# A decoder block on eight cores: the softmax maxima turned by one product and added by 32-row-tile products, the halves of a softmax joined, and the loads issued in stages

### What does this kernel compute?

```python
att = jnp.einsum('bhqd,bhkd->bhqk', q, k) * (1.0 / np.sqrt(hs))
att = jnp.where(causal, att, jnp.float32(-jnp.inf))
att = jax.nn.softmax(att, axis=-1)
y = jnp.einsum('bhqk,bhkd->bhqd', att, v)
...
```

### What was edited?

The negated maxima are written with a stride of 8 into a zeroed 128x128 tile, in one VectorE instruction over all 16 heads. One product with the identity turns that tile, ScalarE evicts it, and the products that add the maxima now contract over the 32 rows of a head group (mask column times turned maxima) instead of over 64 queries. Exponential and value products (and the decay product of the retention) are one step instead of two. The masks of the turned scores are added just ahead of the turned scores and no longer ahead of the scores. The loads are issued from SyncE alone, in another order, the expert weights in halves, and with waits for earlier loads between them. The mask tables are made with fewer VectorE instructions. The planner's costs are adapted.

```diff
-    for n in range(2):
-        o += [(("mx", l, n), "DVE", 700, [("sc", l, 0)]),
-              (("sub", l, n), "PE", 470, [("mx", l, n)]),
-              (("ex", l, n), "ACT", 620, [("sub", l, n)]),
-              (("pv", l, n), "PE", 470, [("ex", l, n), ("ve", l, 0)] + [("pv", l, 0)] * n)]
-    o += [(("rc", l, 0), "DVE", 1060, [("pv", l, 1)]),
+    o += [(("mx", l, 0), "DVE", 1380, [("sc", l, 0)]),
+          (("mt", l, 0), "PE", 220, [("mx", l, 0)]),
+          (("mte", l, 0), "ACT", 280, [("mt", l, 0)]),
+          (("sub", l, 0), "PE", 500, [("mte", l, 0)]),
+          (("ex", l, 0), "ACT", 1000, [("sub", l, 0)]),
+          (("pv", l, 0), "PE", 950, [("ex", l, 0), ("ve", l, 0)])]
+    o += [(("rc", l, 0), "DVE", 960, [("pv", l, 0)]),
           (("y", l, 0), "DVE", 290, [("rc", l, 0)])]
...
-            for s in streams:
-                sp.dma_start(s.mask_i[:, :], mask_d[s.number].partition_broadcast(128)).then_inc(s.loaded["mask"], 16)
-            for s in streams:
-                sp.dma_start(s.ctxT[:, :], ctxT_d[s.number]).then_inc(s.loaded["ctx"], 16)
+
+            sp.wait_ge(loaded["a0qk"], 16)
+            sp.dma_start(f.ctxT[:, :], ctxT_d[0]).then_inc(f.loaded["ctx"], 16)
+            sp.dma_start(bo[:, :], rows[0:512].rearrange("(n p) -> p n", p=128), allow_slow_non_contiguous=True).then_inc(loaded["bias"], 16)
+            sp.wait_ge(loaded["a0vo"], 16)
             sp.dma_start(sq[:, 4:8, :], squares[:, 4:8, :]).then_inc(loaded["c0"], 16)
+            sp.dma_start(f.mask_i[:, :], mask_d[0].partition_broadcast(128)).then_inc(f.loaded["mask"], 16)
+            sp.wait_ge(g.loaded["xT"], 16)
+            sp.dma_start(g.ctxT[:, :], ctxT_d[1]).then_inc(g.loaded["ctx"], 16)
+            sp.dma_start(g.mask_i[:, :], mask_d[1].partition_broadcast(128)).then_inc(g.loaded["mask"], 16)
+            sp.dma_start(col[:, :], cols).then_inc(loaded["bias"], 16)
             sp.dma_start(wg_sb[:, :], moe_g).then_inc(loaded["moe_g"], 16)
-            sp.dma_start(w1_sb[:, :, :], moe_w1).then_inc(loaded["moe_1"], 16)
-            sp.dma_start(w2_sb[:, :, :], moe_w2).then_inc(loaded["moe_2"], 16)
-            sp.dma_start(sq[:, 8:12, :], squares[:, 8:12, :]).then_inc(loaded["r1"], 16)
+            sp.wait_ge(loaded["c0"], 16)
+            sp.dma_start(w1_sb[:, 0:4, :], moe_w1[:, 0:4, :]).then_inc(loaded["moe_1"], 16)
+            sp.dma_start(w2_sb[:, 0:8, :], moe_w2[:, 0:8, :]).then_inc(loaded["moe_2"], 16)
+            sp.wait_ge(loaded["moe_1"], 16)
+            sp.dma_start(w1_sb[:, 4:8, :], moe_w1[:, 4:8, :]).then_inc(loaded["moe_1"], 16)
+            sp.wait_ge(loaded["moe_2"], 16)
+            sp.dma_start(w2_sb[:, 8:16, :], moe_w2[:, 8:16, :]).then_inc(loaded["moe_2"], 16)
+            sp.wait_ge(loaded["moe_1"], 32)
...
+            sp.dma_start(sq[:, 8:12, :], squares[:, 8:12, :]).then_inc(loaded["r1"], 16)
+            sp.wait_ge(loaded["moe_2"], 32)
             sp.dma_start(sq[:, 12:16, :], squares[:, 12:16, :]).then_inc(loaded["s1"], 16)
             sp.dma_start(sq[:, 16:20, :], squares[:, 16:20, :]).then_inc(loaded["c1"], 16)
-            sp.dma_start(sq[:, 20:21, :], squares[:, 20:21, :]).then_inc(loaded["f1"], 16)
-            sp.dma_start(gw2_sb[:, :, :], gw2r).then_inc(loaded["f1"], 16)
             sp.wait_ge(cleared, 2)
+            a, b = r_at["gb2"]
+            sp.dma_start(gb2c[:, :], rows[a:b].rearrange("(p o) -> p o", o=1), allow_slow_non_contiguous=True).then_inc(loaded["late"], 16)
...
+            sp.wait_ge(loaded["r1"], 16)
+            sp.dma_start(sq[:, 20:21, :], squares[:, 20:21, :]).then_inc(loaded["f1"], 16)
+            sp.dma_start(gw2_sb[:, :, :], gw2r).then_inc(loaded["f1"], 16)
             sp.dma_start(base1[:, :], ff_w1).then_inc(loaded["gen1"], 16)
+            sp.wait_ge(loaded["c1"], 16)
             sp.dma_start(tw1_sb[:, :, :, :], ff_tw1).then_inc(loaded["gen1"], 16)
             sp.dma_start(base2[:, :], ff_w2).then_inc(loaded["gen2"], 16)
+            sp.wait_ge(loaded["gen1"], 32)
             sp.dma_start(tw2_sb[:, :, :, :], ff_tw2).then_inc(loaded["gen2"], 16)
...
-                        causal_mask(s, (3, 0, 2))
+                        causal_mask(s, (3, 0, 2), 0)
...
                         if l == "c0":
-                            key_mask(s, (3, 2))
+                            key_mask(s, (3, 2), 0)
                         elif l in SELF:
-                            causal_mask(s, (1,))
-                        scores(s, s.K if l in SELF else s.Kc, l != "c1").then_inc(s.sem["sc"], 1)
+                            causal_mask(s, (1,), 0)
+                        K = s.K if l in SELF else s.Kc
+                        scores(s, K, l != "c1")
+                        if l == "c0":
+                            key_mask(s, range(4), 1)
+                        elif l in SELF:
+                            causal_mask(s, range(4), 1)
+                        scores_turned(s, K, 256, l != "c1").then_inc(s.sem["sc"], 1)
                     elif name == "sub":
 
-
-                        if due := w.done(s, "mx", l, i):
+                        if due := w.done(s, "mte", l):
+                            pe.wait_ge(s.sem["mte"], due.count)
+                        for j in range(4):
+                            for q in range(GB):
+                                for g in range(4):
+                                    p, t, at = slice(32 * g, 32 * g + 32), slice(SEQ * q, SEQ * q + SEQ), 256 + SEQ * j
+                                    last = mm(ps[t, g, at:at + SEQ], jmask[p, j:j + 1].to_broadcast([32, SEQ]), s.mT[p, t], start=False, stop=True)
+                        last.then_inc(s.sem["sub"], 1)
+                    elif name == "mt":
+                        if due := w.done(s, "mx", l):
                             pe.wait_ge(s.sem["mx"], due.count)
-                        for g in (2 * i, 2 * i + 1):
-                            for j in range(4):
-                                for q in range(GB):
-                                    t, at = slice(SEQ * q, SEQ * q + SEQ), 256 + SEQ * j
-                                    last = mm(ps[t, g, at:at + SEQ], s.mx[t, 4 * g + j:4 * g + j + 1].to_broadcast([SEQ, SEQ]), ident[t, t],
-                                              start=False, stop=True)
-                        last.then_inc(s.sem["sub"], 1)
+                        mm(ps[:, 0, 0:GT], s.mx[:, :], ident[:, :], start=False, stop=True).then_inc(s.sem["mt"], 1)
                     elif name == "pv":
-                        if l == "r1":
-                            if due := w.done(s, "dm", l, i):
-                                pe.wait_ge(s.sem["dm"], due.count)
-                        else:
-                            if due := w.done(s, "ex", l, i):
-                                pe.wait_ge(s.sem["ex"], due.count)
+                        before = "dm" if l == "r1" else "ex"
+                        if due := w.done(s, before, l):
+                            pe.wait_ge(s.sem[before], due.count)
                         if due := w.done(s, "ve", l):
                             pe.wait_ge(s.sem["ve"], due.count)
                         V_ = s.Vc if l in CROSS else s.V
                         for j in range(4):
                             for part in range(1 if l == "r1" else 2):
-                                for g in (2 * i, 2 * i + 1):
+                                for g in range(4):
                                     for q in range(GB):
                                         t = slice(SEQ * q, SEQ * q + SEQ)
                                         lhs = onespad[t, 32 * j:32 * j + 32] if part else V_[t, 160 * g + 32 * j:160 * g + 32 * j + 32]
...
-                        if due := w.done(s, "sub", l, i):
+                        if due := w.done(s, "sub", l):
                             act.wait_ge(s.sem["sub"], due.count)
-                        o = s.PT[:, 8 * i:8 * i + 8, :].rearrange("p (g j) q -> p g (j q)", j=4)
-                        fn(o, ps[:, 2 * i:2 * i + 2, 256:512], ACT.Exp, scale=SCALE).then_inc(s.sem["ex"], 1)
+                        o = s.PT[:, :, :].rearrange("p (g j) q -> p g (j q)", j=4)
+                        fn(o, ps[:, :, 256:512], ACT.Exp, scale=SCALE).then_inc(s.sem["ex"], 1)
+                    elif name == "mte":
+                        if due := w.done(s, "mt", l):
+                            act.wait_ge(s.sem["mt"], due.count)
+                        fn(s.mT[:, :], ps[:, 0, 0:GT], ACT.Copy).then_inc(s.sem["mte"], 1)
...
-                        i4 = ps[:, 2 * i:2 * i + 2, 0:256].rearrange("p g (j k) -> p g j k", k=SEQ)
-                        v.tensor_reduce(s.mx[:, 8 * i:8 * i + 8].rearrange("p (g j) -> p g j", j=4), i4, AX.X, ALU.max, negate=True)\
+                        if l == "a0":
+                            dve.wait_ge(padded, 1)
+                        i4 = ps[:, :, 0:256].rearrange("p g (j k) -> p g j k", k=SEQ)
```

(103 more changed lines are left out.)

18 lines of the change are left out of this document (8 added, 10 removed).

### What did one profiled run look like?

The page is one execution under the profiler, slowest core; times in us unless marked ns, Lnnn a source line. Parts: engine busy times, 40 slices in busy tenths (PEclk is TensorE's granted clock), DMA queues, the critical chain, the costliest instruction groups (busy, mean ns, idle before and its releaser), DMA issues.

```text
span 172.0 us, 6554 instructions; the slowest of 8 cores (163.3 to 172.0 us)
## 1 busy us (share of the span) xinstructions
PE 135.3 (79%) x3031; PEld 108.8 (63%) x3031; DVE 67.8 (39%) x189; ACT 35.1 (20%) x92; POOL 24.6 (14%) x63
## 2 busy tenths in 40 slices
PE   0395764659997859999689799779748999999981
PEld 0374753547876759999568578568736884653540
DVE  7725002051535270387748152532133234343312
ACT  3010211001223144555101303204100240110010
POOL 8400000012009012224301300100001000101001
PEclk9999699785699985899956759999985599999999
DMA  3698899930000000000000000000000000000000
GB/s 49 160 319 260 218 267 303 363 133 6 4 4 4 4 0 4 0 2 2 0 8 0 0 4 4 4 6 4 4 8 0 4 4 0 4 0 15 0 0 15
DMA packets 5461, 9.39 MB, mean 55 GB/s; under 512 B 2481, under 2 KB 4154, under 8 KB 4922
## 3 DMA queue, kind: packets, MB, share of 16 engines
q1 hardware_dynamic: 4746, 8.97, 17.5%
q10 hardware_dynamic: 688, 0.01, 0.2%
HBM read 8.85 MB, written 0.13 MB: 52 GB/s over the span
## 4 chain that ended last, share of the span: by engine, by line
PE 69%; issue 18%; DMA 3%; ACT 3%; DVE 3%; POOL 1%; POOLq 0%; SPq 0%
PE f_ps L522 40%; PE s_ps L522 28%; DMA sq<-in_squares 3%; DVE s_mx L984 1%; PE s_ps L716 1%; ACT s_PT L880 1%; DVE s_rz L989 1%; DVE f_rz L989 1%; DVE f_PT L1112 0%; DVE s_x L1026 0%; POOLq L292 0%; PE f_ps L732 0%; POOL f_rstd L1211 0%; PE f_ps L716 0%; ACT tb1T L898 0%
## 5 line engine op out<-in xcount | busy, mean ns | idle before, releaser
L522 PE MATMUL s_ps<-s_PT,onespad 64*32 64x64 f32 x256 | 8.8, 228 | 5.8 <-issue 5.8
L522 PE MATMUL f_ps<-ident,f_mx 64*64 64x64 f32 x256 | 10.3, 244 | 3.1 <-issue 3.1
L989 DVE RECIPROCAL f_rz<-f_ps 128x128 f32<-128x128 f32 x4 | 3.8, 957 | 21.6 <-PE f_ps L522 21.6
L522 PEld LDWEIGHTS f_ps<-ident,f_mx 64*64 64x64 f32 x256 | 9.6, 156 | 3.7 <-issue 3.6
L522 PE MATMUL s_ps<-ident,s_mx 64*64 64x64 f32 x256 | 11.2, 250 | 0.7 <-DVE s_mx L984 0.7
L1211 POOL TENSOR_TENSOR f_rstd<-f_var,neghalf 128x1 f32<-128x1 f32 x6 | 3.3, 549 | 58.1 <-DVE f_var L1021 58.0
L522 PEld LDWEIGHTS s_ps<-ident,s_mx 64*64 64x64 f32 x256 | 10.2, 162 | 1.8 <-DVE s_mx L984 1.2
L522 PE MATMUL f_ps<-f_xT,sq 128*128 128x128 f32 x18 | 4.8, 376 | 8.2 <-DMA sq<-in_squares 7.0
L522 PEld LDWEIGHTS s_ps<-s_PT,onespad 64*32 64x32 f32 x256 | 6.8, 115 | 6.1 <-issue 6.1
L880 ACT ACTIVATE f_PT<-f_ps 128x512 f32<-128x512 f32 x8 | 4.8, 597 | 26.6 <-PE f_ps L522 26.6
L1211 POOL TENSOR_TENSOR s_rstd<-s_var,neghalf 128x1 f32<-128x1 f32 x6 | 3.3, 551 | 47.8 <-DVE s_var L1021 47.8
(11 more groups left out here) (296 smaller groups left out, 292.1 us busy)
## 6 DMA issues: line engine op xcount, KB each, us to landing
tw_sb<-in_ff_tw SPq DMA_DIRECT2D x2, 2048.0 KB, 15.3
w_sb<-in_moe_w SPq DMA_DIRECT2D x2, 1024.0 KB, 10.2
sq<-in_squares SPq DMA_DIRECT2D x4, 256.0 KB, 6.4
base<-in_ff_w SPq DMA_DIRECT2D x2, 256.0 KB, 9.4
sq<-in_squares SPq DMA_DIRECT2D x2, 128.0 KB, 5.8
gw_sb<-in_gw2r SPq DMA_DIRECT2D x1, 128.0 KB, 6.1
f_xT<-in_xT SPq DMA_DIRECT2D x1, 64.0 KB, 2.7
s_xT<-in_xT SPq DMA_DIRECT2D x1, 64.0 KB, 5.7
```

The source lines that it names most:

```text
L522: return nc.tensor.matmul(o, lhsT, rhs, start=start, stop=stop, skip_group_check=True)
L989: v.reciprocal(s.rz[:, :, :], ps[:, 0:2, SEQ:2 * SEQ]).then_inc(s.sem["rc"], 1)
```

### How fast was the old version?

| | before |
|---|---|
| median of 3 runs (lowest to highest) | 173.8 us (173.08 to 174.26) |
| the profiled execution | 174.41 us |
| its span on the slowest core (all cores) | 172.0 us (163.3 to 172.0) |
| mean granted TensorE clock, by core | 0.868 to 0.926 |
| TensorE busy / VectorE / ScalarE / GpSimd | 135.3 / 67.8 / 35.1 / 24.6 us |
| TensorE busy adding the maxima, both streams | 11.2 + 10.3 us |
| chain that ended last | TensorE 69%, issue 18%, DMA 3%, ScalarE 3%, VectorE 3% |
| DMA engines busy, 0 to 10, 10 to 20, 20 to 30, 30 to 40 us | 56%, 89%, 100%, 60%; 1 to 2% afterwards |
| eviction of 128x128 on ScalarE | 0.28 us |
| bytes read | 8.85 MB |

### Faster or slower?

New time over old: 0.966, so faster.

The changed kernel takes 167.96 us (median of 4, 167.74 to 168.79), the kernel before 173.97 us in the same comparison. The ratio is 0.966, with a 95% interval from 0.961 to 0.971: 6 us faster, 3.4%. So a mean over the cores is given there too. In some executions, among them the profiled ones of the experiments with the old loads, with only the staged loads and with the halves again, one or two cores run some per cent longer at a lower clock, so for these the median of the cores stands beside the mean where it matters.

A forecast was written before the change was run, and what follows sets the result against it. The prediction took TensorE to bound the kernel, busy 79% of the span. Its sum was 173.8 - 6 (loads and start) - 4.5 (softmax) = 163.3 us, given as 163.5 us, between 156 and 171 us.

The forecast's parts named there:

- TensorE's unexplained gaps between 15 and 39 us: Load phase: four chain gaps of 3.06, 1.52, 3.96 and 1.83 us, together 10.4 us, read as instructions late behind bulk loads.
- the staging wins 5 us there: Load phase: staged transfers keep fewer bytes ahead of the instructions; half the gap time counted back, 5 us.
- 1 us at the start: Start of the kernel: weights and tables ready sooner, counted as 1 us.
- TensorE saves 10 us in the adding: Softmax: cheaper adding of the maxima, less about 0.35 us of turning, saves 1.2 us eight times, some 10 us.
- 4 to 5 us of it reach the end: Softmax: of the 10 us that TensorE saves, 4 to 5 us were counted as shortening the kernel.
- the longer chain of a stream: Softmax: whole maximum, whole exponential and an added eviction give 1 to 2 us more latency per layer, partly hidden.
- the longer chains are not hidden: Softmax, slow side: 8 layers times 1 us exposed, less 3 us at the start, ends at 179 us; slower had 0.07.
- 6 us for the loads: Load phase and start: 5 us from gaps counted back plus 1 us from weights and tables ready sooner.
- 4.5 us for the softmax: Softmax: the amount put into the sum for the 4 to 5 us counted of TensorE's 10 us saving.

### Why was the prediction near, and which of its terms were off?

The main cause of the 6 us (173.97 to 167.96 us) is the cheaper adding of the maxima. One layer's adding in one stream went from 2.08 to 0.91 us of TensorE at the full clock, and over the whole kernel TensorE spends 14.0 us on it with the turning, instead of 20.8. With this one part undone and all others kept, the kernel took 172.34 us beside 171.76 us for the kernel before: no gain is left. With only the loads staged it took 172.8 us beside 172.88. With all but the staging it took 169.27 us beside 172.88. In the mean of the cores' spans the four are 165.2, 166.1, 164.2 and, for the whole change, 162.0 us, with 165.9 us for the kernel before. So the staging gives nothing by itself and 1 to 2 us on top of the new softmax, and the new softmax without it gives 2 to 4 us. The figures of the whole change, 167.96 and 162.0 us, come from its own comparison and not from the one with these runs. The smaller parts of the change (the new place of the masks, the mask tables, the order of the steps) were not undone one by one, but the kernel with only the old adding put back keeps all of them and has no gain.

The prediction was 163.5 us, with 156 to 171 us as its range. Point by point:

- **That TensorE's unexplained gaps between 15 and 39 us are instructions arriving late behind the bulk loads: right.** Both kernels stop after the same numbers of product records, 219, 347, 475 (474 in one of them) and 602, 127 or 128 apart, and one packet of the instruction queue holds 128 products and their weight loads. Each gap over 0.8 us in the two kernels ends 0.8 to 1.7 us after such a packet has landed. With about half of the bytes left out, the gaps that begin between 13 and 52 us fell from 11.7 to 4.5 us and the kernel took 159.38 us.
- **That the staging wins 5 us there and 1 us at the start: this is the term that failed.** It was right up to the 603rd product record, which starts 6.9 us sooner with only the loads staged (38.2 to 31.3 us, mean of the cores). The prediction took this lead as kept. But the staged transfers last until 50 us instead of 39, with the weights that the feed-forward mixes (4.5 MB, first used at 126 us or later) at their end, and at the 1005th record the lead was 1.1 us in the old softmax and 1.2 to 1.4 us in the new, no more than the cores scatter. The changed kernel's longest gap, 7.31 us at 32 us, lies between the issue of the first of these weights at 30 us and its landing at 42 us. With these weights held back until stream f had normed its second layer, the gaps that begin between 13 and 52 us fell from 11.7 to 7.0 us, the 1005th record started 6.1 us sooner, and the kernel took 162.88 us, near what the prediction had expected of the change itself.
- **The 1 us at the start was read off one core.** The slowest core started its first product at 7.04 us before and 4.91 after, but the mean of the cores went only from 4.9 to 4.4 us, and the cores of the kernel before lay between 3.8 and 7.0.
- **That TensorE saves 10 us in the adding: mis-sized, 6.8 us.** The single price was right (0.91 us measured, 0.95 us assumed). But the turning product took 0.55 us for each layer and stream (4.4 us over 8) instead of 0.35, and the new products often ran at the lower clock.
- **That 4 to 5 us of it reach the end: near in size, and by luck, as the reason was another.** The prediction expected the longer chain of a stream to eat the rest. In the load phase it was the supply of instructions that ate it: with the old loads the new softmax reached the 603rd record at 37.6 us against 38.2 and the 1005th at 54.0 against 52.4. Products that finish sooner only reach the end of their packet sooner; the gaps grew from 9.3 to 12.8 us. After the loads nothing was eaten: from the 1005th to the 3000th record, the turning left out, the kernels with the new adding took 100.0 to 103.4 us and those with the old 106.0 to 106.9. The 6.4 us between the kernel before and the changed one in this stretch are more than the adding saves there, which is 4.2 us; the joined value products take 2.1 us less of TensorE, and it idles 1.3 us less.
- **That the longer chains are not hidden, the way to the slow side: it did not happen.** The maximum in one piece takes 1.23 us against twice 0.69, the exponential 1.02 against twice 0.60. All gaps of TensorE after 52 us together went from 14.5 to 13.7 us, mean of the cores. With the exponential and the value products in halves again the mean span was 162.1 us against 162.0.

So the forecast of a faster kernel held, but not the working: of the two terms, 6 us for the loads and 4.5 us for the softmax, the first was three to six times too large, and the second was met for another reason.

What the sum did not hold at all is the clock. The mean granted clock went from 0.893 to 0.837, and to 0.834 with the old loads, while with only the loads staged it was 0.897. So it falls with the new softmax and not with the staging. With the old adding put back it was 0.871, with the halves put back 0.865, so neither of these two parts of the new softmax accounts for all of it. At the lower level the 64 records of turned scores took 1.28 us, at the full clock 0.91. How much of the saving this gave back was not isolated. An estimate from these numbers: at two levels, 1.0 and 0.5, the mean says 21% of the span before and 33% after at the lower one, some 18 us more, and work there takes 1.4 times as long, which makes at most 5 us. The kernel with the late mixing weights had 0.866.

### What carries over to other kernels?

Of a gap of TensorE that nothing released, count the instructions ahead of it: if it comes after equal numbers of instructions in two versions of a kernel, suspect that the program itself is late, and look whether a packet of the instruction queue lands shortly before the gap ends. Faster products in that stretch bought nothing here. There it pays to hold back the large loads that are used last: one wait ahead of 4.5 MB took the kernel from 0.966 to 0.950 of the time before (medians 167.96 and 162.88 us, from different comparisons), a gain of 3 to 5 us. The intervals of the two ratios, 0.961 to 0.971 and 0.936 to 0.963, just overlap; the mean spans by run, 161.1 to 163.1 and 154.4 to 157.5 us, do not. The place to hold them back to is one where 128 products take long: on the slowest core the held-back weights moved from 50 to 71 us, where each 128 records took 8 to 15 us, and cost no gap over 0.8 us. And the gain of staged loads must be read after the last of them has landed, not in the middle.

### What was not expected of the hardware?

- Small products eat their program faster than it comes even without bulk loads. In none of the eight kernels does a packet of TensorE's instructions start less than 3.2 us after the one before it, and 128 records of the new adding take under 2 us at the full clock. The chain of the kernel before has three gaps where the DMA engines are 1 to 2% busy, after the 2124th, 2380th and 2508th record, spaced by 256 and 128 (start, duration):

```profile
114.88 1.15 issue
...
122.87 0.89 issue
...
125.62 1.86 issue
```

- The form of the tiles decides on the cost of many small products: 64 records of 64 rows by 64 columns took 2.08 us, 64 of 32 by 64 took 0.91 us. The Trainium skill, "TensorEngine Tiling (Array Packing)", section "Available Configurations", lists 4 tiles of the first form and 8 of the second; the old products used only the two on the diagonal and the new ones all eight. Of that factor of four the trace shows 2.3.
- The value products joined over four head groups took 1.47 us at the full clock for a layer in one stream (106.04 to 107.51 us in the changed kernel), where the two halves took 1.89 us (106.80 to 108.69 us in the kernel before). The prediction had counted nothing for that. With the halves put back the stretch after the loads grew by 2.0 us in the median of the cores and the mean span by 0.1 us, so whether it moved the end is open.
- The lower mean clock in a kernel whose TensorE is less busy was not expected. On the changed kernel's slowest core it was 1.00 from 90 to 94 us with TensorE 72% busy, 0.81 in the mean from 94 to 98 us with TensorE 70% busy, 0.50 from 98 to 102 us with TensorE busy throughout, and back at 1.00 from 104 us.
